# A recommendation tower on one core: one-hot columns in a ring of three half-table buffers

### What is the reference?

```python
e = jnp.stack([tbl_0[ids[:, 0]], ..., tbl_25[ids[:, 25]]], axis=1)
combined = jnp.concatenate([dense[:, None, :], e], axis=1)           # 2048 x 27 x 128
interactions = jnp.einsum('bfd,bgd->bfg', combined, combined)
z = jnp.concatenate([dense, interactions[:, iu, ju]], axis=1)        # iu, ju: upper triangle
h = jnp.concatenate([z, dense], axis=1)
h = jnp.maximum(h @ W_top1 + b_top1, 0.0)
h = jnp.maximum(h @ W_top2 + b_top2, 0.0)
y = h @ W_top3
```

### Which lines change?

The two buffers become three, used in turn by all halves: half h of table j of macro tile m has the number 20 m + 2 j + h, and its buffer is that number modulo 3. A build waits until the half three numbers earlier has been read. Order of instructions, sizes and arithmetic stay.

```diff
-    HOTS = 2
+    HOTS = 3
...
+    def hot_number(m, j, h):
+
+        return m * 2 * NS + 2 * j + h
...
-                    v = hot[c // HALF][:, c % HALF, :]
+                    v = hot[hot_number(m + 1, j, c // HALF) % HOTS][:, c % HALF, :]
...
                 for h in range(2):
-                    if h == 0:
-
-                        wait(dve, hot_read, m * NS + j)
-                    elif j > 0 and isinstance(m, int) and m == 0:
-                        dve.wait_ge(x_filled, x_before(0, start_use(j - 1) + 1))
-                    elif j > 0:
-                        dve.wait_ge(x_filled, x_before(m - 1, x_use(m - 1, "table", j - 1) + 1))
...
+                    earlier = hot_number(m, j, h) - HOTS
+                    if earlier >= 0:
+
+                        m0, j0, h0 = earlier // (2 * NS), earlier // 2 % NS, earlier % 2
+                        if h0 == 0:
+                            dve.wait_ge(hot_read, m0 * NS + j0 + 1)
+                        elif m0 == 0:
+                            dve.wait_ge(x_filled, x_before(0, start_use(j0) + 1))
+                        else:
+                            dve.wait_ge(x_filled, x_before(m0 - 1, x_use(m0 - 1, "table", j0) + 1))
                     these = slice(h * HALF, (h + 1) * HALF)
                     dve.tensor_tensor(
-                        hot[h][:], ids_all[0:VK, j % IDS, :].unsqueeze(1).broadcast_to([VK, HALF, MACRO]),
+                        hot[hot_number(m, j, h) % HOTS][:], ids_all[0:VK, j % IDS, :].unsqueeze(1).broadcast_to([VK, HALF, MACRO]),
```

### What does the profiler show before the change?

How to read it: one execution, slowest core, us unless ns; L and a number is a source line. 1 busy time by engine, 2 the same in 40 slices (tenths; PEclk the granted TensorE clock), 3 DMA queues, 4 the chain that set the end, 5 groups by cost and what they waited for, 6 DMA issues and landing times.

```text
span 439.0 us, 8713 instructions
## 1 busy us (share of the span) xinstructions
PE 398.5 (91%) x3384; PEld 380.7 (87%) x3384; DVE 292.0 (67%) x445; ACT 243.4 (55%) x558; POOL 287.6 (66%) x263
## 2 busy tenths in 40 slices
PE   1866788799999999999999999999999999997997
PEld 1765687798999899998999899998999899986976
DVE  3999554787667866777667847777677857633251
ACT  3432665367453845486454844495455745486462
POOL 0688778687768676786768676786757876766000
PEclk9999998699999999999999999999999999998999
DMA  6998244222623134221533153322523152122000
GB/s 184 245 247 230 65 90 98 52 70 54 109 65 81 45 74 105 76 58 50 111 71 74 38 84 103 73 58 55 112 61 73 43 106 57 44 50 54 2 2 0
DMA packets 24609, 35.92 MB, mean 82 GB/s; under 512 B 6297, under 2 KB 18721, under 8 KB 24569
## 3 DMA queue, kind: packets, MB, share of 16 engines
q1 hardware_dynamic: 16376, 18.57, 19.7%
q0 software_dynamic: 8192, 16.79, 15.3%
HBM read 35.33 MB, written 0.01 MB: 81 GB/s over the span
## 4 chain that ended last, share of the span: by engine, by line
PE 73%; DVE 13%; ACT 5%; issue 4%; DMA 3%; POOL 0%; SPq 0%; POOLq 0%; DVEq 0%; ACTq 0%
PE gram_ps L415 22%; PE x_ps L396 14%; PE x_ps L397 13%; DVE hot L872 9%; PE x_ps L379 5%; PE tail_ps L456 5%; PE tail_ps L457 5%; PE tail_ps L458 5%; DMA rows<-in_tbl_dram,ids_sb 2%; PE tail_ps L448 2%; DVE pairs L851 2%; ACT x L635 2%; ACT pairs L635 1%; PE tail_ps L491 1%; DMA x<-in_tbl_dram 1%
## 5 line engine op out<-in xcount | busy, mean ns | idle before, releaser
L345 POOL DMA_INDIRECT rows<-in_tbl_dram,ids_sb x256 | 286.8, 1120 | 116.7 <-issue 40.0
L872 DVE TENSOR_TENSOR hot<-ids_all,row_f 125x1024 fp32r<-125x1024 int32 x160 | 188.8, 1220 | 51.7 <-PE x_ps L397 48.0
L396 PE MATMUL x_ps<-hot,table_hi 125*128 125x256 f32 x640 | 163.6, 293 | 28.5 <-DVE hot L872 16.6
L397 PE MATMUL x_ps<-hot,table_lo 125*128 125x256 f32 x640 | 157.8, 284 | 0.0
L396 PEld LDWEIGHTS x_ps<-hot,table_hi 125*128 125x128 f32 x640 | 123.1, 192 | 33.4 <-issue 22.5
L397 PEld LDWEIGHTS x_ps<-hot,table_lo 125*128 125x128 f32 x640 | 123.4, 193 | 0.0
L415 PE MATMUL gram_ps<-x 128*108 128x108 f32 x1024 | 112.4, 265 | 1.4 <-issue 0.6
L415 PEld LDWEIGHTS gram_ps<-x 128*108 128x108 f32 x1024 | 107.0, 181 | 2.8 <-issue 0.8
L635 ACT ACTIVATE picked<-x_ps 128x256 f32<-128x256 f32 x80 | 30.6, 382 | 85.4 <-PE x_ps L397 85.2
L635 ACT ACTIVATE gram<-gram_ps 44x208 f32<-44x208 f32 (+3 forms) x136 | 45.9, 337 | 30.7 <-PE gram_ps L415 27.3
L851 DVE COPY gram<-gram_ps 44x208 f32<-44x208 f32 (+1 forms) x120 | 44.3, 369 | 19.3 <-PE gram_ps L415 15.8
(11 more groups left out here) (74 smaller groups left out, 340.8 us busy)
## 6 DMA issues: line engine op xcount, KB each, us to landing
ids_all<-in_selected_ids_dram SPq DMA_DIRECT2D x80, 128.0 KB, 4.3
rows<-in_tbl_dram,ids_sb POOLq DMA_INDIRECT x256, 2.6
x<-in_tbl_dram SPq DMA_DIRECT2D x6, 448.0 KB
stage<-in_tbl_dram SPq DMA_DIRECT2D x3, 448.0 KB
rows<-in_r_dense_features_dram SPq DMA_DIRECT2D x16, 64.0 KB, 1.9
stage<-in_W_pairs_dram SPq DMA_DIRECT2D x1, 702.0 KB
stage<-in_W_dense_dram SPq DMA_DIRECT2D x2, 256.0 KB
stage<-in_W_dram SPq DMA_DIRECT2D x1, 512.0 KB
```

What stands on the lines that cost most here:

```text
L345: pool.indirect_dma_start(out=rows[t][:, slot, :], out_offset=None, in_=tables[GATHERED[slot - 1]], in_offset=bass.IndirectOffsetOnAxis(ap ...
L396: first = pe.matmul(bank, table_hi[j][:, c, :], v, start=(c == 0), stop=False)
L397: last = pe.matmul(bank, table_lo[j][:, c, :], v, start=False, stop=(c == VC - 1))
L872: dve.tensor_tensor(hot[h][:], ids_all[0:VK, j % IDS, :].unsqueeze(1).broadcast_to([VK, HALF, MACRO]), row_f[0:VK, these].unsqueeze(2).bro ...
```

### How fast was the old version?

| | before |
|---|---|
| measured, median of 3 | 440.55 us |
| the profiled execution's own time | 440.81 us |
| its span | 439.0 us |
| TensorE (PE) busy | 398.5 us, 91% |
| VectorE (DVE) busy | 292.0 us, 67% |
| building one half of one-hot columns | 160 times, 1220 ns each |
| TensorE waiting for one-hot columns | 16.6 us in 15 waits, longest 3.0 us |
| PE busy in 160 to 212 us | 51.21 of 52.00 us |

### What was predicted before the run?

TensorE was taken to set the pace from 110 to 370 us, busy 51.21 of every 52 us. The terms gave 440.55 - 3.9 - 0.2 = 436.4 us; the prediction was 436.6 us, range 434.0 to 439.8 us.

### What happened to the run time?

Change in run time: +2.9%.

With three buffers the kernel takes 456.28 us (median of 10 runs, 450.2 to 461.05) against 441.21 us before (437.89 to 443.01); the ratio is 1.0286, with a 95% interval of 1.023 to 1.0341. By the ratio the change costs 12.6 us; the two profiled executions lie 17.0 us apart.

What follows compares the result with a forecast made beforehand.

Steps and rivals of the forecast that it cites:

- the wait that goes, and its size: TensorE's one-hot waits at table 2 of a macro tile: 0.65 us less in each of 6 macro tiles, 3.9 us.
- a sixth near 102 us: One more table 2 wait of 0.8 us, in the first macro tile with a tail, making 4.8 us of waits.
- the loading stage gives little: At the start VectorE, busy 10.00 of 10 us, is bound by its own order; a buffer more saves perhaps 0.2 us.
- the 3.0 us wait behind the splitting of the weights: TensorE's longest wait, at 80.9 us, stays, since that build follows the splitting in VectorE's program.
- no other wait of TensorE stands behind it: Table 2, built about 0.6 us earlier, meets no further TensorE wait, so each of 6 macro tiles gains 0.65 us.
- builds, matmuls and bytes stay the same: In the whole kernel, the amount of this work is unchanged; no time was added for it.
- The rival that was named: TensorE's clock falls in two more stretches, about 3.4 us lost in each, some 443 us; over 1% slower: chance 0.04.

Runs made afterwards that it cites:

- run 20: Not a label of a run: the text reads "In the whole run", then "20 gathers", counted with three buffers against 3 with two.
- the ring: The changed kernel, three buffers used in turn instead of the two of the kernel before: 456.28 us, ratio 1.0286.

### Why was the prediction wrong?

The forecast was 436.6 us, faster by 0.9%; the kernel takes 456.28 us, slower by 2.9%.

**The main cause.** The earlier builds run back to back and hold up GpSimd's gathers, whose issue falls behind TensorE. A gather that begins during a one-hot build ends only some 0.8 us after it, or after the last of a train of builds: the longest from 110 to 370 us took 3.43 us, against 0.94 us undisturbed. Over 2.2 us there took 15 gathers with three buffers and 1 with two. In the whole run 20 gathers were held past the end of one build by the next with three buffers, and 3 with two. The mean went from 1120 to 1262 ns. With the 0.3 us between two gathers, the 32 of a macro tile need 39.4 to 40.9 + 9.6 = 49.0 to 50.5 us (summed in the timeline, third to seventh macro tile), where TensorE's macro tile needs about 48.2 us (48.15 us where 4 of the 32 were left out); before, they needed 34.5 to 35.3 + 9.6 = 44.1 to 44.9 us. So the lead of the gathers is used up, TensorE waits for rows (20.9 us, 5.1 us before), and after one wait of 6.6 us its clock was down as well. Of the 17.0 us between the two profiled executions, these waits are 15.8 us more, TensorE's busy time is 4.9 us more, and its waits for one-hot columns are 3.9 us less (12.7 us, 16.6 us before). Three runs show it. With the three buffers kept and the old waits put back, the time was 442.46 us and the gathers 1119 ns. With the early builds kept, and each only started some 0.2 us later after the one before it, the time was 440.19 us and the gathers 1130 ns. With the early builds as in the change, and 4 of 32 gathers left out after the first macro tile, the time was 437.32 us.

**Right: the wait that goes, and its size.** It was said that the five waits of 0.8 us for table 2 would go and that a macro tile would shorten by 0.65 us. All five went, a sixth near 102 us fell from 0.8 to 0.2 us, and wherever gathers kept up the macro tile did shorten: from 48.80 to 48.15 us with 4 of 32 gathers left out, to 48.36 us with the later start of each build. The forecast itself stands 0.2 us above the sum of its terms (436.4 us), for which it gives no reason.

**Right: the loading stage gives little, and the 3.0 us wait behind the splitting of the weights stays.** VectorE is busy 10.00 of 10 us from 20 to 30 us in both kernels, and the wait is still 3.0 us. The 0.2 us that it was to give did not come: up to 60 us, TensorE's waits for one-hot columns went from 8.9 to 9.5 us.

**The step that failed: "no other wait of TensorE stands behind it".** The sum took TensorE's listed waits for all that could bind, and "builds, matmuls and bytes stay the same" for the cost of everything else. It never asked what VectorE's moved work does to GpSimd, and so put at nothing a term that measured 36 us more of gathers and 15.8 us more of waits for rows. The profile before showed the contention: gathers had a mean of 1120 ns where most took 0.94 us, and from 94 us on all 42 that took over 1.0 us ran beside a build. Its margin could be read too: 44.1 us of 48.8 us were already used.

**The rival that was named missed the cause.** The way to a slower end was sought in TensorE's clock alone: two more stretches of lower clock, some 443 us. The clock did fall, to 0.55 for about 5 us, but behind a stall of 6.6 us, and that stall was a wait for rows.

**Which inputs collide.** The Trainium skill's page "SBUF — State Buffer", section "Who interferes with whom", says that a VectorE instruction with two SBUF inputs contends with a GpSimd instruction that reads SBUF. The same page of the Trainium skill, section "Summary: rules for kernel authors", says that of these two the second to issue is blocked until the first is done. The trace agrees on who is held: the build reads the wanted row numbers (`ids_all`) and the table's own (`row_f`) from SBUF, the gather its indices (`ids_sb`). In the kernel before, of the 81 gathers during which a build was running 0.12 us after they began, 62 took over 1.0 us. The 59 with a copy or subtraction that has an input in PSUM running at that moment took at most 0.949 us. The trace goes further in one point: where builds follow each other closely, the gather can wait for the train, not for one instruction.

**Open.** In the kernel before, too, builds follow each other closely, and gathers mostly got in between two of them; in the ring they often did not. The traces of six kernels, before, after and four variants, show one difference at the border of two builds. Where the second started 1.14 to 1.2 us after the first, a waiting gather got in every time (136 of 136); where it started 1.130 to 1.138 us after, the gather was shut out 60 times of 147. The kernel before has 55 of the wider borders and 23 of the narrower, the ring of three 4 and 70. Why the borders are narrower there, and what decides at a narrow one, was not found. The single stall of 6.6 us is of the profiled run; since the runs spread over 11 us (5 us before), the others need not have it at that place.

### What carries over to other kernels?

A buffer more does not change how much an engine works, but when, so ask which other engine's instructions are slower while this one runs, and how much of its period that engine has left. Look for a group whose mean lies above its shortest instance: that spread can be a contention already there, and a change that makes the neighbour's work denser can feed it. Where a train of instructions shuts another engine out, starting each some 0.2 us later can give back more than the denser train gains: here 440.19 us instead of 456.28 us, though not clearly less than the 441.85 us of the kernel before, timed beside it.

### What did the runs show of the hardware?

- One gather was held through several builds in a row: 3.43 us through three, and once 4.7 us in the first macro tiles. With each build started about 0.2 us later, gathers at the same place took 1.02 and 1.06 us.
- Ten nanoseconds in the spacing of two builds went with another outcome: where the starts lay 1.14 to 1.2 us apart, a waiting gather always got in between (136 of 136), at 1.130 to 1.138 us in 87 of 147 cases.
- VectorE's builds themselves pay next to nothing in this contention: 1220 ns before, 1218 ns after.
- Late gathers can cost more than their delay: one that was issued among the loads of row numbers landed 10.2 us later, where the median was 2.8 us; the DMA engines were busy 0.93 of the time from 213 to 220 us.
